# Class-token products and gate inside the drain steps of the node pass, gate applied ahead of the second product

**Trace summary.** One profiled execution on the slowest core, in us unless ns is written; L12 is line 12 of the kernel. 1 busy time (PEld: TensorE's weight loads), 2 busy tenths in 40 slices (PEclk: granted clock), 3 DMA queues, 4 the chain that ended last, 5 costly groups with the idle time before them and its releaser, 6 DMA issues. The chain is left out here.

```text
span 2853.8 us, 68726 instructions
## 1 busy us (share of the span) xinstructions
PE 2680.4 (94%) x21454; PEld 2399.8 (84%) x21454; DVE 2576.8 (90%) x5421; ACT 2215.8 (78%) x4353; POOL 2099.8 (74%) x2029
## 2 busy tenths in 40 slices
PE   2799999999999998499999999999999999999998
PEld 2677777777777775499999999999999999999996
DVE  5599999999999997499999999999999999999994
ACT  2566666666666663499999999999999999999982
POOL 6666666666666640588888888888888888888881
PEclk9999999999999999599999999999999999999998
DMA  7477777777777753789999999999999989988973
GB/s 268 133 233 239 236 230 235 232 234 238 233 236 228 239 174 116 268 313 351 337 331 336 329 321 324 324 319 318 322 313 316 320 313 312 320 308 310 319 257 120
DMA packets 256710, 777.93 MB, mean 273 GB/s; under 512 B 79719, under 2 KB 87699, under 8 KB 256371
## 3 DMA queue, kind: packets, MB, share of 16 engines
q1 hardware_dynamic: 183980, 563.28, 55.4%
q0 software_dynamic: 69312, 210.37, 25.3%
q10 hardware_dynamic: 3176, 1.29, 0.2%
HBM read 638.90 MB, written 236.69 MB: 307 GB/s over the span
## 5 line engine op out<-in xcount | busy, mean ns | idle before, releaser
L909 PE MATMUL ps<-wr_bd,arena 128*128 128x128 f32 x4704 | 599.0, 278 | 25.3 <-DVE arena L1253 22.0
L909 PEld LDWEIGHTS ps<-wr_bd,arena 128*128 128x128 f32 x4704 | 567.7, 194 | 28.8 <-issue 25.7
L626 POOL DMA_INDIRECT arena<-agg_scratch,nrow x392 | 440.2, 1123 | 79.9 <-issue 67.5
L604 POOL TENSOR_SCALAR arena<-csr_neg,mv,r_n 128x768 f32<-128x768 f32 x392 | 387.3, 988 | 50.7 <-PE ps L763 37.1
L1248 DVE SCALAR_TENSOR_TENSOR ps<-ps,r_n,arena 128x768 f32<-128x768 f32 x392 | 399.0, 1018 | 27.0 <-PE ps L909 18.0
L659 ACT ACTIVATE arena<-ps 128x512 f32<-128x512 f32 x588 | 315.4, 594 | 115.2 <-PE ps L780 84.7
L1253 DVE SCALAR_TENSOR_TENSOR arena<-ps,arena 128x768 f32<-128x768 f32 x392 | 375.3, 958 | 13.4
L616 POOL TENSOR_SCALAR arena<-arena,nm_n,r_n 128x768 f32<-128x768 f32 x392 | 383.8, 979 | 0.8 <-POOL r_n L595 0.6
L708 ACT ACTIVATE t_hi<-ps 128x768 fp32r<-128x768 f32 x392 | 314.6, 803 | 88.9 <-PE ps L763 88.9
L696 ACT ACTIVATE arena<-arena,mv 128x768 f32<-128x768 f32 x392 | 367.8, 938 | 12.8
L1260 DVE TENSOR_TENSOR t_lo<-ps,t_hi 128x768 fp32r<-128x768 f32 x392 | 373.6, 953 | 3.0 <-ACT t_hi L708 3.0
(11 more groups left out here) (204 smaller groups left out, 6225.0 us busy)
## 6 DMA issues: line engine op xcount, KB each, us to landing
arena<-in_x SPq DMA_DIRECT2D x196, 768.0 KB
arena<-in_x_cols SPq DMA_DIRECT2D x392, 384.0 KB
out<-arena SPq DMA_DIRECT2D x195, 768.0 KB, 5.7
agg_scratch<-agg_ring SPq DMA_DIRECT2D x196, 384.0 KB
dst_all<-in_dst_rows SPq DMA_DIRECT2D x28, 256.0 KB
arena<-in_x,e_slot POOLq DMA_INDIRECT x392
arena<-agg_scratch,nrow POOLq DMA_INDIRECT x392
dst_all<-in_dst_rows SPq DMA_DIRECT2D x28, 192.0 KB
```

Of the source, the lines that this page charges most:

```text
L604: pool.tensor_scalar(g_ring[:, g, :].rearrange("p (c f) -> p c f", f=P), csr_neg[:, None, :].to_broadcast([P, NC, P]), mv1[:, w, 2 * (v % ...
L626: pool.indirect_dma_start(g_ring[:, g, :], None, agg_d, bass.IndirectOffsetOnAxis(nrow[:, v, 3:4], 0), bounds_check=EP - 1, oob_is_err=Fal ...
L909: last = nc.tensor.matmul(pair(1)[:, i * P:(i + 1) * P], xt_ring[:, g, i * P:(i + 1) * P], wr_bd[:], start=True, stop=True)
```

**Old kernel.**

| what | value |
|---|---|
| time, median of 3 | 2829.86 us (2828.59 to 2830.64) |
| span of the profiled execution | 2853.8 us |
| PE busy | 2680.4 us, 94% |
| DVE busy | 2576.8 us, 90% |
| ACT busy | 2215.8 us, 78% |
| POOL busy | 2099.8 us, 74% |
| mean granted TensorE clock | 0.979 |

**Task.**

```python
for i in range(NCLS):                       # NCLS = 6, five experts, D = 768, H = 96
    tok = cls_tokens[:, i]
    eouts = [_gelu(tok @ A1_W[a] + A1_b[a]) @ A2_W[c] + A2_b[c] for a, c in PAIRS[i]]   # two pairs
    out = jnp.stack(eouts, axis=-1)
    gate = jax.nn.softmax(tok @ G_W[i], axis=-1)
    thr = jnp.sort(gate, axis=-1)[..., -(K + 1)]
    mask = (gate > thr[..., None]).astype(gate.dtype)
    g = gate * mask
    g = g / jnp.clip(jnp.sum(g, axis=-1, keepdims=True), 1e-06)
    cls_outs.append(jnp.sum(out * g[:, None, :], axis=-1))
```

**Modification.** The weights of the up products are loaded at step NT and those of the down products at NT+4, each when the x tiles that lay there are used up. The PE, ACT and DVE parts of the class tokens' work move into the steps NT+7 to NT+16. The gate is computed ahead of the down product, spread over the partitions by a small product with ones, and multiplied into the GELU's result, so that one down product takes both experts. One sum without a scale remains. The queue that writes the output issues the class tokens' rows before it waits for the last transfers of the others.

```diff
+C_UP = 7
+C_GATE = 8
+C_EXP = 9
+C_NORM = 10
+C_GB = 11
+C_HM = 12
+C_DOWN = 13
+C_OUT = 16
...
-                    if isinstance(t, int) and t == NT + 10:
+                    if isinstance(t, int) and t == NT:
+                        sp.wait_ge(s_y, A1_FREE)
+                        sp.dma_start(a1_sb, a1w.rearrange("(c p) a h -> p c a h", p=P)).then_inc(l_cls, 16)
+                    if isinstance(t, int) and t == NT + 4:
+                        sp.wait_ge(s_y, A2_FREE)
+                        sp.dma_start(a2_sb[0:HID, :, :], a2w).then_inc(l_a2, 16)
...
+            sp.wait_ge(s_cout, 1)
+            sp.dma_start(out[0:NCLS, :], co[:, 1, :]).then_inc(d_cls, 16)
             for u in range(XR // PAIR):
                 sp.wait_ge(d_out[u], 16 * (NT // XR))
-            sp.wait_ge(s_cout, 1)
-            sp.dma_start(out[0:NCLS, :], co[:, 2, :]).then_inc(d_cls, 16)
...
-            for a in range(NEXP):
-                nc.scalar.activation(hc[0:HID, a, :], ps[0:HID, 0, a * NCLS:(a + 1) * NCLS], ACT.Gelu,
-                                     bias=a1b_sb[:, a:a + 1]).then_inc(s_chg, 1)
-            act.wait_ge(s_cmax, 1)
-            nc.scalar.activation(gt[:, 4:6], gt[:, 0:2], ACT.Exp).then_inc(s_cexp, 1)
+                    if isinstance(t, int) and t == NT + C_EXP:
+                        act.wait_ge(s_cmax, 1)
+                        nc.scalar.activation(gt[:, 4:6], gt[:, 0:2], ACT.Exp).then_inc(s_cexp, 1)
+                    if isinstance(t, int) and t == NT + C_GB:
+                        act.wait_ge(l_cls, 16 * 3)
+                        act.wait_ge(s_ch, 1)
+                        for a in range(NEXP):
+                            nc.scalar.activation(hc[0:HID, a, :], ps[0:HID, 3, a * NCLS:(a + 1) * NCLS], ACT.Gelu,
+                                                 bias=a1b_sb[:, a:a + 1]).then_inc(s_chg, 1)
...
-            for s in range(2):
-                for lo, hi in ((0, 512), (512, D)):
-                    for a in range(NEXP):
-                        last = nc.tensor.matmul(pair(1 + s)[0:NCLS, lo:hi], hm[:, s, a, :], a2_sb[:, a, lo:hi],
-                                                start=(a == 0), stop=(a == NEXP - 1))
-            last.then_inc(s_cs, 1)
+                    if isinstance(t, int) and t == NT + C_UP:
+                        pe.wait_ge(l_cls, 16 * 3)
+                        pe.wait_ge(s_clst, PAIR)
+                        pe.wait_ge(s_y, NT)
+                        for i in range(NC):
+                            last = nc.tensor.matmul(ps[0:NCLS, 2, 0:2 * NCLS], cls_t[:, i, :], gw_sb[:, i, :],
+                                                    start=(i == 0), stop=(i == NC - 1))
+                        last.then_inc(s_cg, 1)
+                    if isinstance(t, int) and NT + C_UP <= t < NT + C_UP + 3:
+                        for a in range(2 * (t - NT - C_UP), min(NEXP, 2 * (t - NT - C_UP) + 2)):
+                            for i in range(NC):
+                                last = nc.tensor.matmul(ps[0:HID, 3, a * NCLS:(a + 1) * NCLS], a1_sb[:, i, a, :],
+                                                        cls_t[:, i, :], start=(i == 0), stop=(i == NC - 1))
...
+                    if isinstance(t, int) and t == NT + C_GB:
+                        pe.wait_ge(s_cmax, 2)
+                        nc.tensor.matmul(ps[0:HID + 1, 2, P:P + 2 * NCLS], ones[0:NCLS, 0:HID + 1], gdiag[:],
+                                         start=True, stop=True).then_inc(s_cg, 1)
+                    if isinstance(t, int) and NT + C_DOWN <= t < NT + C_DOWN + 2:
+                        if t == NT + C_DOWN:
+                            pe.wait_ge(l_a2, 16 * 2)
+                            pe.wait_ge(s_chm, 1)
+                        lo, hi = ((0, 512), (512, D))[t - NT - C_DOWN]
+                        for a in range(NEXP):
+                            last = nc.tensor.matmul(pair(1)[0:NCLS, lo:hi], hm[:, a, :], a2_sb[:, a, lo:hi],
+                                                    start=(a == 0), stop=(a == NEXP - 1))
...
+                    if isinstance(t, int) and t == NT + C_HM:
+                        dve.wait_ge(s_chg, NEXP)
+                        dve.wait_ge(s_cg, 2)
+                        for s in range(2):
+                            for i in range(NCLS):
+                                a, c = PAIRS[i][s]
+                                last = V.tensor_tensor(hm[:, c, i:i + 1], hc[:, a, i:i + 1],
+                                                       ps[0:HID + 1, 2, P + s * NCLS + i:P + s * NCLS + i + 1], ALU.mult)
+                        last.then_inc(s_chm, 1)
+                    if isinstance(t, int) and t == NT + C_OUT:
+                        dve.wait_ge(s_cs, 1)
+                        dve.wait_ge(l_clsx, 16)
+                        V.tensor_tensor(co[:, 1, :], pair(1)[0:NCLS, :], co[:, 0, :], ALU.add).then_inc(s_cout, 1)
```

More of the change, by code:

```diff
@@ L69 @@
 L_ST = 20
+A1_FREE = NT - XR + -(-NC * NEXP * HID // D)
+A2_FREE = NT - XR + -(-(NC * NEXP * HID + NEXP * D) // D)
+C_UP = 7
[6 more added lines that the diff above has]
+C_OUT = 16
 GT0 = [[0, 1, 0, 0, 1, 0], [0, 1, 0, 0, 0, 1], [0, 0, 1, 0, 1, 0],
@@ L157, in gnn_ffn_kernel @@
         a2_sb = part(2880, NEXP, D, rows=HID + 1)
-        co = part(6720, 3, D, rows=NCLS)
+        co = part(6720, 2, D, rows=NCLS)
         sel_sb = part(17108, D, rows=HEADS)
@@ L255, in gnn_ffn_kernel @@
         hc = sb("hc", [HID + 1, NEXP, NCLS])
-        hm = sb("hm", [HID + 1, 2, NEXP, NCLS])
+        hm = sb("hm", [HID + 1, NEXP, NCLS])
+        gdiag = sb("gdiag", [NCLS, 2 * NCLS])
         lg = sb("lg", [NCLS, NCLS, 2])
@@ L296, in gnn_ffn_kernel @@
         s_v = sem("s_v")
-        s_sv = sem("s_sv")
+        s_ones = sem("s_ones")
         s_wgv = sem("s_wgv")
@@ L304, in gnn_ffn_kernel @@
         s_idx = sem("s_idx")
-        s_csr = sem("s_csr")
         s_es = sem("s_es")
@@ L394, in gnn_ffn_kernel @@
         l_cls = sem("l_cls")
+        l_a2 = sem("l_a2")
         s_clsx = sem("s_clsx")
@@ L495, in _ @@
                             .then_inc(d_xt[g], 16)
-                    if isinstance(t, int) and t == NT + 10:
+                    if isinstance(t, int) and t == NT:
[4 more added lines that the diff above has]
+                        sp.dma_start(a2_sb[0:HID, :, :], a2w).then_inc(l_a2, 16)
+                        sp.dma_start(a2_sb[HID:HID + 1, :, :], a2b.rearrange("(o a) d -> o a d", o=1)).then_inc(l_a2, 16)
+                    if isinstance(t, int) and t == NT + 12:
+                        sp.wait_ge(s_clsx, PAIR)
+                        sp.dma_start(cls_d.rearrange("(p k) c -> p k c", k=PAIR), cls_x).then_inc(d_clsx, 16)
+                    if isinstance(t, int) and t == NT + 14:
+                        sp.wait_ge(d_clsx, 16)
                         sp.wait_ge(s_y, NT)
-                        sp.dma_start(a1_sb, a1w.rearrange("(c p) a h -> p c a h", p=P)).then_inc(l_cls, 16)
-                        sp.dma_start(a2_sb[0:HID, :, :], a2w).then_inc(l_cls, 16)
-                        sp.dma_start(a2_sb[HID:HID + 1, :, :], a2b.rearrange("(o a) d -> o a d", o=1)).then_inc(l_cls, 16)
+                        sp.dma_start(co[:, 0, :], cls_d).then_inc(l_clsx, 16)
                     to = t - L_ST
@@ L736, in _ @@
                             .then_inc(s_st1, 1)
-            act.wait_ge(l_cls, 16 * 5)
-            act.wait_ge(s_ch, 1)
-            for a in range(NEXP):
-                nc.scalar.activation(hc[0:HID, a, :], ps[0:HID, 0, a * NCLS:(a + 1) * NCLS], ACT.Gelu,
-                                     bias=a1b_sb[:, a:a + 1]).then_inc(s_chg, 1)
-            act.wait_ge(s_cmax, 1)
-            nc.scalar.activation(gt[:, 4:6], gt[:, 0:2], ACT.Exp).then_inc(s_cexp, 1)
+                    if isinstance(t, int) and t == NT + C_EXP:
[7 more added lines that the diff above has]
+                                                 bias=a1b_sb[:, a:a + 1]).then_inc(s_chg, 1)
         @block.tensor
@@ L755, in _ @@
                                         start=(c == 0), stop=(c == NC - 1))
-            last.then_inc(s_sv, 1)
-            nc.tensor.matmul(ps[:, 2, 0:P], ones[:], wr_bd[:], start=True, stop=True).then_inc(s_csr, 1)
+            last.then_inc(s_ones, 1)
+            nc.tensor.matmul(ps[:, 2, 0:P], ones[:], wr_bd[:], start=True, stop=True).then_inc(s_ones, 1)
             pe.wait_ge(s_v, 5)
@@ L911, in _ @@
                         last.then_inc(s_res, 1)
-            pe.wait_ge(s_te2, NT)
-            pe.wait_ge(l_cls, 16 * 5)
-            pe.wait_ge(s_clst, PAIR)
-            for a in range(NEXP):
[L917 to L923, removed]
@@ L924, in _ @@
-            last.then_inc(s_cg, 1)
-            pe.wait_ge(s_chm, 1)
-            pe.wait_ge(s_o, NT)
-            for s in range(2):
-                for lo, hi in ((0, 512), (512, D)):
-                    for a in range(NEXP):
-                        last = nc.tensor.matmul(pair(1 + s)[0:NCLS, lo:hi], hm[:, s, a, :], a2_sb[:, a, lo:hi],
```

(39 more changed lines are left out.)

**Forecast.** TensorE was taken to set the end: the 29.5 us tail goes, 11.7 us enter the drain, 2.6 fill idle, 2.5 are stalls; the profile ends near 2837.5 against 2853.8, 16 us less. Forecast 2814 us, range 2810.5 to 2820.5.

**After the run.** The kernel needs nearly the same time, 0.49% less.

The changed kernel takes 2816.15 us, median of 4 runs (2811.23 to 2817.83), against 2829.9 us before (2828.59 to 2830.64). The ratio is 0.9951, 95% interval 0.9939 to 0.9963: 13.8 us less, inside the predicted range.

A forecast was written before the change was run, and what follows sets the result against it.

The forecast's parts named there:

- TensorE sets the end: Behind the tiles' last down product, class tokens run alone until 2851.70; the change takes this whole 29.5 us tail away.
- 11.7 us of class products enter the drain: Between drain steps: up products 4.7 us, one set of down products 6.5, and the gate products, at full clock.
- The last tile's down product takes 1.3 us for 2.26: At the end of the drain, the last product of the tiles should take 1.3 us, against 2.26 at the low clock.
- 2.6 us of idle are filled: Between 2812 and 2820 TensorE idles about 2.6 us waiting for VectorE's sums; the class down products fill this.
- 2.5 us of new stalls come in: In the drain, gate chain and multiplications hold up VectorE's sums, and ScalarE's table change may delay a GELU: 2.5 us.
- The last down product ends 10.6 us later: At the drain's end, the last down product ends about 10.6 us later, at 2832.8.
- 16 us less in all: After a 1 us sum and 3.3 us output transfer, the end comes at about 2837.5, against 2853.8.
- The clock: high through the drain in the sum: The estimate counted the class products and the tiles' last down product in the drain at full clock.
- the rival: Six-column up products bring the low clock from NT+7 through the drain: about 26 us more, 2840 us; slower had chance 0.02.

**Why the prediction was right, and which of its steps missed.**

The main cause of the gain: the class tokens' work stood alone behind the last tile, 31.6 us from the last down product of the tiles to the end, much of it at half the clock. With half of its down products dropped and the rest between the drain steps, that stretch is 5.0 us, and the stretch ahead of it, from the last residual product on, is 9.9 us longer. One trace of the changed kernel gives 16.7 us, a second one 13.5, the timed medians 13.8 and, in a second session, 14.3. Dropping the second set of down products alone, with everything still behind the drain, brought 7.1 us (2822.93 us against 2830.0 of the kernel before); moving the work alone, with both sets, brought 7.4 (2822.6). Neither is the whole, and together they make it up.

Point by point:

- *TensorE sets the end, and the 29.5 us behind its last product for the tiles go away.* Right: the end still follows this product, after 5.0 us for 31.6, and what is left there is VectorE's sum and the output transfer.
- *11.7 us of class products enter the drain (4.7 of up products, 6.5 of down products, 0.5 for the gate).* 12.3 us entered: 5.03, 6.64 and 0.66. Right within 0.6 us.
- *The last tile's down product takes 1.3 us for 2.26, at full clock.* 1.27.
- *2.6 us of idle are filled, and 2.5 us of new stalls come in.* The filling is right, and the stalls were put at twice their size: TensorE's idle time in the drain fell by 1.3 us, not by 0.1, and its only new wait is 1.24 us for VectorE's sum behind the gate chain. Taking ten operations of that chain away brought 0.4 us on the path, as another wait, for a GELU that stood behind a table load of 1.28 us, took its place.
- *The last down product ends 10.6 us later, the end follows by 4.7, 16 us less in all.* In the first trace it was 9.9, counted from the last residual product, 5.0 and 16.7.
- *The clock: high through the drain in the sum, or, as the strongest way to a slower kernel, low throughout from the short up products.* This is the step that missed. In most traces it was neither. In the profiled execution of the first session, the fastest at 2811.23 us, the clock was 1.00 up to the end of the last down product. In a second profiled execution it fell to 0.5 twice, each time right behind a group of six-column products; the tiles' products that followed took up to 1.92 us for 1.05, and the drain was 3.2 us longer (50.9 us for 47.7 from the last residual product to the end). So the fall that the rival named was there with about an eighth of its price of 26 us. In the kernel that moves the work but keeps both sets of down products, the slowest execution (2827.31 us) was profiled: the clock fell inside the first group of short products, stayed at 0.50 for 12 us, and the work ahead of the class down products took 6.0 us more. With the up products done as 480-column products the clock stayed at 1.00 in the one trace, and the median, in another session, was 2812.9 us, 2.8 below the changed kernel's 2815.7. That fits the distance between the 16.7 us of the first trace and the timed 14, but it is not shown to be the whole of it.

So the closeness of the number owes something to luck: 1.2 us too much for stalls stood against up to 3.2 us for a clock that the sum took as high.

The clock's behaviour is not a matter of pauses alone. In the kernel before, TensorE was idle for 2.6 of the 8 us from 2812 to 2820, and near 2819 the clock fell. With these pauses filled by products that nobody reads, the clock held until the up products, the last down product of the tiles took 1.29 us for 2.26, and then the clock fell inside the up products, with TensorE at 100% busy; the kernel took 2828.1 us for 2830.0, with no clear difference. The Trainium skill, "TensorE: Matmul & The Clock Gate", section "HAM oscillation — how this bites in real kernels", advises against idle gaps of TensorE, as they bring the low clock. The fall near 2819 agrees in its direction: it came behind pauses of at most 1.1 us each, and was gone when they were filled. But the next fall came at a busy time of 100%, so here the lack of pauses was not enough. The same page, section "What's actually happening", says that the low clock is the default and activity releases it. The class down products agree: at 100% busy, with 256 to 512 columns, they began at 0.5 in the kernel before, at 2833.51, and went on at 1.00 from about 2839.7.

That the short products bring the low clock is argued and not proven. For it: in the four traces with short products in the drain the clock fell in three, each time inside or right behind a group of them, and it fell inside them when they stood behind a drain without pauses; the times of the changed kernel spread from 2811.2 to 2819.4 us, those of the kernel with wide products over 0.6 us in five of six executions. Open: the wide form was traced once, it also loads weights five times less often, and the changed kernel was not timed in its session. How often the low clock shows in executions that were only timed is not known.

**What to carry to other kernels.**

Small work that stands in line behind a pipeline's last step can be better put between the drain steps, even where the busiest engine is nearly full there: here the move alone, with the same products, brought 7.4 us, as the waits for the small operations were covered and less of the work ran at the low clock. A stretch of matmuls that counts as fully busy in the profile can still see the granted clock fall, so read the clock beside the busy time, and from more than one trace. Where short products can be swapped so that the wide operand moves, this is worth a trial; here it measured 2.8 us less, without the turn of the result that a correct kernel would need. When one wait of the drain is shortened, read which other engine's wait is ready to take its place before a gain is put down for it.

**What the runs showed of the hardware.**

- Groups of 24 six-column products at the high clock (1.00) took 2.13 and 1.96 us, also in the execution of the changed kernel whose clock fell right behind them, and there the price landed on the products that follow. With both sets of down products in the drain the clock fell inside the first group, which took 2.54 us, and the second, at 0.50, took 3.69.
- 60 product instructions of six columns and 12 of 480 columns took the same time, 5.03 and 5.04 us, at the high clock.
- The granted clock fell from 1.00 to 0.50 with TensorE busy 100% of the time, in the kernel with filled pauses between 2802 and 2804.
- A table load of ScalarE behind the exponential and ahead of a GELU took 1.28 us, and the activation started within 0.01 us of its end (2791.19 + 1.28, then 2792.48). The Trainium skill, "ScalarE: Activation LUTs", section "What ACT_TABLE_LOAD costs", has about 1283 ns for the load and a drain of some 1380 ns besides; the trace agrees with the first, and no idle time of the drain's size stands beside the load here, which began 0.02 us after the activation before it.
